# Rounding of the last block's weights moved from VectorE and GpSimd together to VectorE alone

## The chip, the cores and the metric

One Trainium2 chip; the program runs on all 8 cores, and each core computes one of the 8 batch elements with its own copy of the weights. Nothing is exchanged between cores. The time is the device time of the slowest core, in microseconds; three runs of the kernel before are given. A core has five engines with a queue each: TensorE (PE), VectorE (DVE), ScalarE (ACT), GpSimd (POOL) and SyncE (SP), which issues nearly all DMAs. They meet at semaphores.

## The reference, cut to what matters

A decoder of four layers over x of 128 tokens by 512 per core. Each layer adds a gated attention and a gated feed-forward part, each on a layer norm of x. The last feed-forward part (of layer 3) rounds its weights to a small float with one scale per block of 32:

```python
def _quant_elem(x, mbits):
    e = jnp.floor(jnp.log2(jnp.maximum(jnp.abs(x), 2.0 ** (-30))))
    e = jnp.maximum(e, 0.0)
    step = jnp.exp2(e - mbits)
    return jnp.clip(jnp.round(x / step) * step, -max_norm, max_norm)
def _mx_quant(x, mbits):                       # x in blocks of 32
    amax = jnp.max(jnp.abs(xb), axis=-1, keepdims=True)
    scale = jnp.exp2(jnp.floor(jnp.log2(amax)) - 2)
    return _quant_elem(xb / scale, mbits) * scale
def _mx_linear(x, w):
    return jnp.matmul(_mx_quant(x, 3), _mx_quant(w, 1).T)
out = _mx_linear(silu(_mx_linear(x, w_gate)) * _mx_linear(x, w_up), w_down)
```

The three weights are 1376x512, 1376x512 and 512x1376. They do not depend on x, so they can be rounded at any time before the last block.

## The kernel before

**Stages.** The eight parts run one after the other, since each needs x of the one before. The first 220 us or so belong mostly to the layer 0 feed-forward part (Nf4), which dequantizes its own weights. From then on the parts are short chains between engines, and the weight rounding of the last block is spread among them.

**Pieces.** Class MxWeights cuts the three weights into 34 pieces: 22 of gate and up (128x512, the last two with 96 rows) and 12 of down (128x512, 128x512 and 128x352, four times). The elements of a block lie 16 apart in a row (by_block, by_element), so that the limit of each block can be read as a row of 16. For each piece SP loads it into one of 4 raw buffers; DVE takes the exponents (L1095), their maximum by block (L1097), three small products (L1099 to L1101) and the rounding constant ex (L1103); POOL adds ex to the weights and subtracts it again (L1206, L1210), which rounds them into one of 6 bf16 buffers; DVE clips from both sides (L1110, twice); PE transposes the piece (L1244) and ACT copies it out of PSUM (L1255, L1261).

**Order.** Each engine's order is written out by hand. On DVE, `mxw.steps(dve, range(a, b))` runs, for each piece p, first scaled(p) and then clipped(p - 1): DVE prepares one piece while POOL rounds the one before. N2 to N6 are 3, 3, 8, 24 and 26, the first piece after a given layer norm: pieces 0 to 2 fall into the end of Nf4, 3 to 7 into layer 1's feed-forward part, 8 to 23 into layer 2's attention, 24 and 25 into layer 2's feed-forward part, 26 to 33 into layer 3's attention. POOL's other work in this stretch is the power -1/2 of each layer norm (L178, L1859).

**What waits for what.** The load of piece p waits until piece p - 4 is rounded. `transposed(p)` on PE waits for both clips of p, and PE takes its queue in order, so whatever stands behind a transpose waits too. Three places matter: `mxw.transposes(pe, range(22, 23))` stands ahead of `kept_busy(chip, pe, 6, 60)` and f2.tensor (layer 2's feed-forward part); `range(25, 27)` ahead of `kept_busy(chip, pe, 3, 50)` and a3.scores; `range(29, 32)` ahead of `kept_busy(chip, pe, 6, 50)` and a3.output. kept_busy (L209) issues matmuls whose results nobody reads. a3.output waits as well for a3.divided on DVE (L1834, L1836), and a3.updated adds the result to x. In the last block itself f3.x_rounded does the same rounding on x, all on DVE (L1095 to L1110, with L1134 and L1136 as addition and subtraction).

Of the kernel before, what the change touches and what calls it, by code (L numbers as in the profile page):

```python
# [1146 lines left out]
class MxWeights:  # L1147
# [4 lines left out]
    def __init__(self, chip, region, nf4):  # L1152
        self.chip, sem, take = chip, chip.sem, region.take
        self.raw = [take(D) for _ in range(MX_RING)]
        self.out = [take(D, BF16) for _ in range(MX_OUT_RING)]
        nb = D // MXB
        self.am = [take(nb) for _ in range(2)]
        self.mlow = [take(nb) for _ in range(2)]
        self.lim, self.nlim = ([take(nb, BF16) for _ in range(2)] for _ in range(2))
        self.ex = [take(D) for _ in range(2)]  # L1160
        self.wgu = take(KT * BOTH, BF16).rearrange("p (k h) -> p k h", k=KT)
        self.wd = take(MT * D, BF16).rearrange("p (m d) -> p m d", m=MT)

# [4 lines left out]
        self.s_sub = sem("mxw_round_step")  # L1168
# [23 lines left out]

    def scaled(self, dve, p):
        _, r, c = self.piece(p)
        dve.wait_ge(self.s_wl[p % MX_RING], self.landed_before[p % MX_RING] + 16 * (p // MX_RING + 1))
        if p >= 2:
            dve.wait_ge(self.s_sub, 2 * (p - 1))
        mx_magic(self.chip.nc, dve, self.s_sc, 6 * p, self.raw[p % MX_RING][0:r, 0:c], self.ex[p % 2][0:r, 0:c],
                 *self.limits(p), 1)

    def rounded(self, pool, p):
        nc = self.chip.nc
        _, r, c = self.piece(p)
        src, ex = self.raw[p % MX_RING][0:r, 0:c], self.ex[p % 2][0:r, 0:c]
        pool.wait_ge(self.s_sc, 6 * p + 6)
        nc.gpsimd.tensor_tensor(src, src, ex, ALU.add).then_inc(self.s_sub, 1)  # L1206
        pool.wait_ge(self.s_sub, 2 * p + 1)
        if p >= MX_OUT_RING:
            pool.wait_ge(self.s_t, p - MX_OUT_RING + 1)
        nc.gpsimd.tensor_tensor(self.out[p % MX_OUT_RING][0:r, 0:c], src, ex, ALU.subtract).then_inc(self.s_sub, 1)  # L1210

    def clipped(self, dve, p):
        _, r, c = self.piece(p)
        dve.wait_ge(self.s_sub, 2 * p + 2)
        dve.wait_ge(self.s_sc, 6 * p + 6)
# [793 lines left out]
def build_program(nc, args, out):  # L2009
    with ExitStack() as ctx:  # L2010
# [14 lines left out]
        with nc.Block() as block:  # L2025
# [51 lines left out]
            def _(pool):  # L2077
# [271 lines left out]
            def _(dve):  # L2349
# [117 lines left out]
                mxw.clipped(dve, MxWeights.PIECES - 1)  # L2467
# [77 lines left out]
```

## Time and profile before

| | |
|---|---|
| three runs, slowest core | 452.95, 454.33, 454.79 us (median 454.33) |
| span of the profiled execution, slowest core (core 5) | 459.3 us |
| spans of its eight cores | 448.4 to 459.3 us |
| busy on core 5 | PE 382.7, DVE 399.5, ACT 205.5, POOL 109.4 us |

The profiled execution is not one of the three runs, and its own time as a run is not given; its span on core 5 already exceeds all three runs, so the span is compared with spans and the runs with runs. Core 0 (451.7 us) is read beside core 5 where the two differ. "Busy" counts the time in which an engine has an instruction under way; "idle before" is the time it stood before an instruction, with the one that ended it. The instruction durations overlap a little (a small operation of 0.17 us is followed by the next after 0.08 us), so costs are read from start to start.

### The profile page before, as it was taken

Reading aid. Unit: us, or ns where it says so; the run is one execution under the profiler, and the core shown is the slowest. Engines: PE = TensorE matmul, PEld = TensorE weight load, DVE = VectorE, ACT = ScalarE, POOL = GpSimd, SP = SyncE. Lnnn points to the kernel's source line nnn. Section 1 sums busy time; section 2 is a strip of 40 time slices with the busy share of each in tenths; the row PEclk is TensorE's granted clock in tenths of the full one; section 3 lists DMA queues with packets and bytes.
Section 4 is the critical chain, followed back from the end, with each engine's and each line's share of the span. In section 5 each row is a group of like instructions: output and inputs, shape, how many; then the busy total and the mean of one; then the engine's idle time right before and its main releaser. Section 6 shows DMA issues by size and latency. Waiting matters only on the chain.

```text
span 459.3 us, 7551 instructions; the slowest of 8 cores (448.4 to 459.3 us)
## 1 busy us (share of the span) xinstructions
PE 382.7 (83%) x2821; PEld 247.8 (54%) x2821; DVE 399.5 (87%) x655; ACT 205.5 (45%) x656; POOL 109.4 (24%) x110
## 2 busy tenths in 40 slices
PE   3689889798898999998887792849966998958997
PEld 3435435355564566656675492723423768626865
DVE  4699989999997899898388999999999779998592
ACT  3266785979998998941210121204401111220210
POOL 2500000100000000004224544435525336243040
PEclk9757999989998999999798997959998788876888
DMA  5600932022102100205433762243111104100000
GB/s 114 231 17 13 311 108 71 0 70 69 37 34 69 44 15 1 69 1 206 133 166 121 208 210 60 80 151 131 41 39 46 46 2 100 33 16 1 1 1 23
DMA packets 15814, 35.51 MB, mean 77 GB/s; under 512 B 3105, under 2 KB 5025, under 8 KB 14882
## 3 DMA queue, kind: packets, MB, share of 16 engines
q1 hardware_dynamic: 15634, 31.89, 22.4%
q10 hardware_dynamic: 144, 3.15, 1.9%
q8 instruction: 22, 0.36, 0.3%
q14 instruction: 14, 0.11, 0.1%
HBM read 33.65 MB, written 0.26 MB: 74 GB/s over the span
## 4 chain that ended last, share of the span: by engine, by line
PE 40%; DVE 33%; ACT 12%; issue 10%; DMA 2%; POOL 2%; SPq 1%; DVEq 0%; ACTq 0%; POOLq 0%
PE bank L353 16%; PE bank L209 8%; DVE region_nf L1097 6%; DVE region_nf L1095 6%; ACT region_nf L394 5%; DVE region_nf L1103 4%; DVE region_nf L1110 4%; ACT region_nf L305 3%; PE bank L443 3%; DVE region_nf L341 2%; DMA region_scratch<-in_mask 2%; PE bank L494 2%; PE bank L418 1%; DVE region_scratch L1454 1%; ACT region_nf L487 1%
## 5 line engine op out<-in xcount | busy, mean ns | idle before, releaser
L341 DVE TENSOR_SCALAR region_nf<-region_nf 128x1536 f16<-128x1536 f32 x157 | 138.8, 952 | 7.3 <-ACT region_nf L305 5.8
L353 PE MATMUL bank<-region_nf 128*128 128x512 f16 x495 | 128.4, 400 | 9.2 <-ACT region_nf L394 6.6
L1206 POOL TENSOR_TENSOR region_nf<-region_nf 128x512 f32<-128x512 f32 (+2 forms) x34 | 45.3, 1332 | 226.6 <-DVE region_nf L1103 226.6
L353 PEld LDWEIGHTS bank<-region_nf 128*128 128x128 f16 x495 | 47.5, 101 | 65.9 <-issue 13.7
L209 PE MATMUL bank<-ones,ident 128*128 128x128 bf16 x962 | 74.0, 246 | 1.9 <-POOL nf_shift L260 1.9
L209 PEld LDWEIGHTS bank<-ones,ident 128*128 128x128 bf16 x962 | 69.2, 113 | 7.1 <-issue 2.9
L305 ACT ACTIVATE region_nf<-region_nf,nf_rec 128x64 f32<-128x64 f32 x240 | 60.8, 405 | 7.6 <-DVE nf_rec L292 7.6
L1110 DVE TENSOR_TENSOR region_nf<-region_nf 128x512 bf16<-128x512 bf16 (+2 forms) x68 | 58.1, 854 | 2.0 <-POOL region_nf L1210 0.8
L394 ACT ACTIVATE region_nf<-bank,nf_absmax_scaled 128x64 f32<-128x64 f32 x238 | 49.6, 392 | 12.2 <-PE bank L353 7.7
L1210 POOL TENSOR_TENSOR region_nf<-region_nf 128x512 bf16<-128x512 f32 (+2 forms) x34 | 43.7, 1285 | 2.7
L1255 ACT COPY region_nf<-bank 128x512 bf16<-128x512 bf16 (+1 forms) x22 | 12.7, 575 | 59.1 <-PE bank L1244 59.1
L1097 DVE TENSOR_REDUCE region_nf<-region_nf 128x16 f32<-128x512 f32 (+2 forms) x34 | 33.5, 985 | 1.2
L1095 DVE TENSOR_SCALAR region_nf<-region_nf 128x512 uint32<-128x512 uint32 (+2 forms) x34 | 30.5, 897 | 0.1
L1244 PE MATMUL bank<-ident,region_nf 128*128 128x128 bf16 (+2 forms) x132 | 14.6, 239 | 15.6 <-DVE region_nf L1110 12.9
L178 POOL TENSOR_TENSOR ln_rstd<-ln_meanvar,minus_half 128x1 f32<-128x1 f32 x8 | 5.5, 692 | 81.6 <-DVE ln_meanvar L173 81.6
L1244 PEld LDWEIGHTS bank<-ident,region_nf 128*128 128x128 bf16 (+2 forms) x132 | 10.0, 107 | 27.2 <-DVE region_nf L1110 18.7
L443 PEld LDWEIGHTS bank<-h_tr,region_nf 128*128 128x128 f32 (+1 forms) x176 | 22.4, 189 | 2.9 <-issue 0.5
L1103 DVE SCALAR_TENSOR_TENSOR region_nf<-region_nf 128x512 f32<-128x512 f32 (+2 forms) x34 | 22.6, 665 | 0.0
L443 PE MATMUL bank<-h_tr,region_nf 128*128 128x128 f32 (+1 forms) x176 | 22.5, 275 | 0.0
L283 DVE TENSOR_REDUCE nf_absmax<-region_nf 128x24 f32<-128x1536 f32 x11 | 19.2, 1747 | 3.7 <-DMA region_nf<-in_l_w 3.7
L1261 ACT COPY region_nf<-bank 128x512 bf16<-128x512 bf16 (+1 forms) x12 | 6.2, 516 | 25.9 <-PE bank L1244 25.9
L1371 PE MATMUL bank<-region_scratch 96*128 96x256 bf16 x16 | 3.7, 337 | 15.5 <-DVE region_scratch L1454 8.3
(273 smaller groups left out, 513.7 us busy)
## 6 DMA issues: line engine op xcount, KB each, us to landing
region_nf<-in_l_w SPq DMA_DIRECT2D x30, 256.0 KB, 3.7
region_nf<-in_l_wq ACTq DMA_DIRECT2D x1, 3072.0 KB, 11.8
region_nf<-in_l_wo SPq DMA_DIRECT2D x4, 768.0 KB, 5.2
region_nf<-in_l_w_gate SPq DMA_DIRECT2D x10, 256.0 KB, 2.7
region_nf<-in_l_w_up SPq DMA_DIRECT2D x10, 256.0 KB, 2.9
region_nf<-in_l_w_down SPq DMA_DIRECT2D x8, 256.0 KB, 2.9
region_l<-in_l_worg SPq DMA_DIRECT2D x1, 1024.0 KB, 9.7
region_l<-in_l_down SPq DMA_DIRECT2D x1, 1024.0 KB, 12.6
```

Of the source, the lines that this page charges most:

```text
L209: chip.nc.tensor.matmul(chip.bank(bank)[:, 0:P], chip.ident16[:, :], chip.ones16[:, :], start=True, stop=True, skip_group_check=True)
L305: op = self.chip.nc.scalar.activation(self.blocks(c)[:, g, :], self.blocks(c)[:, g, :], ACT.Copy, scale=self.rec[:, c % 2, g:g + 1])
L341: self.chip.nc.vector.tensor_scalar(side, self.raw[c % RAW_RING], BOUNDS[i], step, ALU.is_le if i < ZERO else ALU.is_gt, ALU.mult).then_in ...
L353: mm = self.chip.nc.tensor.matmul(self.chip.bank(5 + j), self.fold[:, i, :], self.sides[at % SIDE_RING][:, j * D:(j + 1) * D], start=(i == ...
L394: op = self.chip.nc.scalar.activation(to[:, 64 * g:64 * g + 64], self.chip.bank(5 + j)[:, 64 * g:64 * g + 64], ACT.Copy, scale=self.ams[:, ...
L443: mm = self.chip.nc.tensor.matmul(self.gate_or_up(m, w), self.wt[n % WT_RING][:, k, 0:r], self.chip.h_t[:, k, :], start=(k == 0), stop=(k ...
L1095: nc.vector.tensor_scalar(ex.bitcast(U32), src.bitcast(U32), EXPO, None, ALU.bitwise_and).then_inc(s, 1)
L1097: nc.vector.tensor_reduce(am, by_block(ex), AX.X, ALU.max).then_inc(s, 1)
L1103: nc.vector.scalar_tensor_tensor(out=by_element(ex), in0=by_element(ex), scalar=1.5 * 2.0 ** (23 - mbits), in1=per_element(mlow), op0=ALU. ...
L1110: nc.vector.tensor_tensor(by_element(out), by_element(out), per_element(limit), op).then_inc(s, 1)
L1206: nc.gpsimd.tensor_tensor(src, src, ex, ALU.add).then_inc(self.s_sub, 1)
L1210: nc.gpsimd.tensor_tensor(self.out[p % MX_OUT_RING][0:r, 0:c], src, ex, ALU.subtract).then_inc(self.s_sub, 1)
```

## The change

POOL is left out of the weight rounding. On DVE a piece is now done from end to end before the next begins: block_limits takes the maximum of the absolute weights by block straight from the raw piece, and then the exponent of these 16 maxima (L1199, L1202; one small operation more than before) and the three products; scaled takes the exponents of all elements, makes ex and adds it; rounded subtracts; clipped clips. So 2 operations of the full width come to DVE for each piece and 2 leave POOL. The semaphore s_sub counts one step for a piece, given by the subtraction, and the loads wait for it as before. The clips of piece p no longer stand behind scaled(p + 1).

```diff
-            sp.wait_ge(self.s_sub, 2 * (p - MX_RING + 1))
+            sp.wait_ge(self.s_sub, p - MX_RING + 1)
...
+    def block_limits(self, dve, p):
...
+        nc.vector.tensor_reduce(am, by_block(self.raw[p % MX_RING][0:r, 0:c]), AX.X, ALU.max, apply_absolute_value=True)\
+            .then_inc(self.s_sc, 1)
+        dve.wait_ge(self.s_sc, at + 1)
+        nc.vector.tensor_scalar(am.bitcast(U32), am.bitcast(U32), EXPO, None, ALU.bitwise_and).then_inc(self.s_sc, 1)
+        dve.wait_ge(self.s_sc, at + 2)
+        nc.vector.tensor_scalar(mlow, am, 0.25 * 1.5 * 2.0 ** 22, None, ALU.mult).then_inc(self.s_sc, 1)
...
     def scaled(self, dve, p):
...
+        nc.vector.tensor_scalar(ex.bitcast(U32), src.bitcast(U32), EXPO, None, ALU.bitwise_and).then_inc(self.s_sc, 1)
+        dve.wait_ge(self.s_sc, at + 6)
+        nc.vector.scalar_tensor_tensor(out=by_element(ex), in0=by_element(ex), scalar=1.5 * 2.0 ** 22,
+                                       in1=per_element(self.limits(p)[1]), op0=ALU.mult, op1=ALU.max).then_inc(self.s_sc, 1)
+        dve.wait_ge(self.s_sc, at + 7)
+        nc.vector.tensor_tensor(src, src, ex, ALU.add).then_inc(self.s_sc, 1)
+
+    def rounded(self, dve, p):
...
+        dve.wait_ge(self.s_sc, 8 * p + 8)
         if p >= MX_OUT_RING:
-            pool.wait_ge(self.s_t, p - MX_OUT_RING + 1)
-        nc.gpsimd.tensor_tensor(self.out[p % MX_OUT_RING][0:r, 0:c], src, ex, ALU.subtract).then_inc(self.s_sub, 1)
+            dve.wait_ge(self.s_t, p - MX_OUT_RING + 1)
+        self.chip.nc.vector.tensor_tensor(self.out[p % MX_OUT_RING][0:r, 0:c], self.raw[p % MX_RING][0:r, 0:c],
+                                          self.ex[p % 2][0:r, 0:c], ALU.subtract).then_inc(self.s_sub, 1)
...
         for p in pieces:
+            self.block_limits(dve, p)
             self.scaled(dve, p)
-            if p:
-                self.clipped(dve, p - 1)
+            self.rounded(dve, p)
+            self.clipped(dve, p)
...
                 ln_rstd(chip, pool, 1)
-                for p in range(0, N2):
-                    mxw.rounded(pool, p)
                 ln_rstd(chip, pool, 2)
...
                 mxw.steps(dve, range(N6 + 7, MxWeights.PIECES))
-                mxw.clipped(dve, MxWeights.PIECES - 1)
                 a3.updated(dve)
```

On DVE, in layer 3's attention, this is what stood around a3.divided before: piece 32's preparation with the clips of piece 31, the division (L1834, L1836), and then piece 33.

```order
L1103 SCALAR_TENSOR_TENSOR region_nf<-region_nf 128x512
L1110 TENSOR_TENSOR region_nf<-region_nf 128x512 x2
L1834 RECIPROCAL region_scratch<-bank 128x512
L1836 TENSOR_TENSOR region_scratch<-bank,region_scratch 128x512
L1095 TENSOR_SCALAR region_nf<-region_nf 128x352
```

In the changed kernel the same place reads as follows (L1854 and L1856 are the division under its new line numbers).

```order
L1217 SCALAR_TENSOR_TENSOR region_nf<-region_nf 128x512
L1220 TENSOR_TENSOR region_nf<-region_nf 128x512
L1228 TENSOR_TENSOR region_nf<-region_nf 128x512
L1110 TENSOR_TENSOR region_nf<-region_nf 128x512 x2
L1854 RECIPROCAL region_scratch<-bank 128x512
L1856 TENSOR_TENSOR region_scratch<-bank,region_scratch 128x512
L1199 TENSOR_REDUCE region_nf<-region_nf 128x11
```

The clips ahead of the division are now those of piece 32 itself, and those of piece 31 stand a whole piece further up; addition and subtraction of piece 32 have come ahead of the division.

At the end of layer 3's attention DVE had piece 33's preparation, the clips of piece 32 and those of piece 33, and then a3.updated (L1841).

```order
L1103 SCALAR_TENSOR_TENSOR region_nf<-region_nf 128x352
L1110 TENSOR_TENSOR region_nf<-region_nf 128x512 x2
L1110 TENSOR_TENSOR region_nf<-region_nf 128x352 x2
L1841 SCALAR_TENSOR_TENSOR x_res<-bank,tanh_g,x_res 128x512
L169 BN_STATS ln_stats<-x_res 128x6
```

Now it has piece 33 alone there, with its addition and subtraction (L1861 is a3.updated).

```order
L1217 SCALAR_TENSOR_TENSOR region_nf<-region_nf 128x352
L1220 TENSOR_TENSOR region_nf<-region_nf 128x352
L1228 TENSOR_TENSOR region_nf<-region_nf 128x352
L1110 TENSOR_TENSOR region_nf<-region_nf 128x352 x2
L1861 SCALAR_TENSOR_TENSOR x_res<-bank,tanh_g,x_res 128x512
L169 BN_STATS ln_stats<-x_res 128x6
```

The two clips of piece 32 have left this place, and the addition and subtraction of piece 33 have come.

## Rows read from the trace of the kernel before

**Rows 1.** The page: busy tenths of VectorE in 40 slices of the span.

```profile
DVE  4699989999997899898388999999999779998592
```

**Rows 2.** Span and mean granted TensorE clock of two cores.

```profile
core 0: 451.7 us, clock 0.928
...
core 5: 459.3 us, clock 0.883
```

**Rows 3.** The chain that ended last on core 5: start us, us, what.

```profile
356.61 5.25 PE bank L209 x60
```

**Rows 4.** Core 5, DVE in order of time: start us, us; pieces back to back.

```profile
267.56 1.49 DVE L1095 TENSOR_SCALAR region_nf<-region_nf 128x512 uint32<-128x512 uint32 x1
...
270.38 0.69 DVE L1103 SCALAR_TENSOR_TENSOR region_nf<-region_nf 128x512 f32<-128x512 f32 x1
270.98 1.83 DVE L1110 TENSOR_TENSOR region_nf<-region_nf 128x512 bf16<-128x512 bf16 x2
272.73 1.49 DVE L1095 TENSOR_SCALAR region_nf<-region_nf 128x512 uint32<-128x512 uint32 x1
```

**Rows 5.** Core 5, DVE in order of time, last layer norm and f3.x_rounded.

```profile
425.59 0.18 DVE L171 BATCH_NORM_AGGREGATE ln_meanvar<-ln_stats 128x2 f32<-128x6 f32 x1
425.80 0.15 DVE L173 TENSOR_SCALAR ln_meanvar<-ln_meanvar 128x1 f32<-128x1 f32 x1
...
427.45 0.43 DVE L1095 TENSOR_SCALAR region_scratch<-h_norm 128x512 uint32<-128x512 uint32 x1
...
429.92 0.69 DVE L1134 TENSOR_TENSOR h_norm<-h_norm,region_scratch 128x512 f32<-128x512 f32 x1
430.64 0.69 DVE L1136 TENSOR_TENSOR region_scratch<-h_norm,region_scratch 128x512 bf16<-128x512 f32 x1
431.37 0.88 DVE L1110 TENSOR_TENSOR region_scratch<-region_scratch 128x512 bf16<-128x512 bf16 x2
```

**Rows 6.** The page's costliest groups: busy us, mean ns | idle before, releaser.

```profile
L1206 POOL TENSOR_TENSOR region_nf<-region_nf 128x512 f32<-128x512 f32 (+2 forms) x34 | 45.3, 1332 | 226.6 <-DVE region_nf L1103 226.6
...
L1110 DVE TENSOR_TENSOR region_nf<-region_nf 128x512 bf16<-128x512 bf16 (+2 forms) x68 | 58.1, 854 | 2.0 <-POOL region_nf L1210 0.8
...
L1210 POOL TENSOR_TENSOR region_nf<-region_nf 128x512 bf16<-128x512 f32 (+2 forms) x34 | 43.7, 1285 | 2.7
...
L1095 DVE TENSOR_SCALAR region_nf<-region_nf 128x512 uint32<-128x512 uint32 (+2 forms) x34 | 30.5, 897 | 0.1
```

**Rows 7.** Core 5, DVE groups by line and form: casts in layer 2's attention.

```profile
L1454 DVE CAST region_scratch<-region_scratch 96x512 bf16<-96x512 f32 x4 | 5.9, 1482 | 0.0
```

**Rows 8.** Core 5, DVE in order of time: waits behind pieces 0, 24 and 25.

```profile
206.28 1.93 DVE L407 TENSOR_TENSOR region_nf<-bank,nf_absmax_scaled 128x512 f32<-128x512 f32 x3 [0.69 <-issue]
209.68 0.29 DVE L459 TENSOR_TENSOR region_nf<-bank,region_nf 128x128 f32<-128x128 f32 x1 [1.47 <-ACT region_nf L452]
...
364.51 0.17 DVE L1569 TENSOR_REDUCE f_neg_max<-bank 128x1 f32<-128x8 f32 x1 [1.68 <-PE bank L1546]
...
372.02 0.75 DVE L1596 SCALAR_TENSOR_TENSOR x_res<-bank,tanh_g,x_res 128x512 f32<-128x512 f32 x1 [1.14 <-PE bank L1555]
```

**Rows 9.** Core 0, DVE in order of time: behind piece 24, a3.divided, a3.updated.

```profile
362.05 0.17 DVE L1569 TENSOR_REDUCE f_neg_max<-bank 128x1 f32<-128x8 f32 x1 [1.06 <-PE bank L1546]
...
413.31 0.69 DVE L1836 TENSOR_TENSOR region_scratch<-bank,region_scratch 128x512 f32<-128x512 f32 x1
...
418.73 0.74 DVE L1841 SCALAR_TENSOR_TENSOR x_res<-bank,tanh_g,x_res 128x512 f32<-128x512 f32 x1
```

**Rows 10.** Core 0, PE in order of time: a3.output.

```profile
414.72 3.65 PE L1798 MATMUL bank<-region_l,region_scratch 128*128 128x512 f32 x8
```

**Rows 11.** Core 0 by stretch: length, busy us of PE, PEld, DVE, ACT, POOL, granted clock, DMA share, GB/s.

```profile
404.00:410.00 6.00, 0.34 (x3) 0.20 (x3) 5.90 (x10) 0.53 (x2) 3.48 (x4) 0.72 0.00 0
410.00:415.00 5.00, 4.94 (x55) 4.91 (x56) 4.93 (x5) 0.59 (x1) 1.13 (x1) 0.65 0.02 3
415.00:419.00 4.00, 3.59 (x12) 1.45 (x10) 3.08 (x10) 0.37 (x1) 2.04 (x2) 1.00 0.00 0
```

More of the change, by code:

```diff
@@ L1167, in __init__ @@
         self.s_sc = sem("mxw_scale_step")
-        self.s_sub = sem("mxw_round_step")
+        self.s_sub = sem("mxw_rounded")
         self.s_clip = sem("mxw_clip_step")
@@ L1191, in limits @@
         return [t[p % 2][0:r, 0:c // MXB] for t in (self.am, self.mlow, self.lim, self.nlim)]
-    def scaled(self, dve, p):
[L1194 to L1202, printed above, removed]
+    def block_limits(self, dve, p):
+        nc, at = self.chip.nc, 8 * p
+        _, r, c = self.piece(p)
+        am, mlow, lim, nlim = self.limits(p)
+        dve.wait_ge(self.s_wl[p % MX_RING], self.landed_before[p % MX_RING] + 16 * (p // MX_RING + 1))
+        nc.vector.tensor_reduce(am, by_block(self.raw[p % MX_RING][0:r, 0:c]), AX.X, ALU.max, apply_absolute_value=True)\
[4 more added lines that the diff above has]
+        nc.vector.tensor_scalar(mlow, am, 0.25 * 1.5 * 2.0 ** 22, None, ALU.mult).then_inc(self.s_sc, 1)
+        nc.vector.tensor_scalar(lim, am, 1.5, None, ALU.mult).then_inc(self.s_sc, 1)
+        nc.vector.tensor_scalar(nlim, am, -1.5, None, ALU.mult).then_inc(self.s_sc, 1)
@@ L1203, in rounded @@
+    def scaled(self, dve, p):
+        nc, at = self.chip.nc, 8 * p
         _, r, c = self.piece(p)
         src, ex = self.raw[p % MX_RING][0:r, 0:c], self.ex[p % 2][0:r, 0:c]
-        pool.wait_ge(self.s_sc, 6 * p + 6)
-        nc.gpsimd.tensor_tensor(src, src, ex, ALU.add).then_inc(self.s_sub, 1)
-        pool.wait_ge(self.s_sub, 2 * p + 1)
+        if p >= 2:
+            dve.wait_ge(self.s_sub, p - 1)
+        nc.vector.tensor_scalar(ex.bitcast(U32), src.bitcast(U32), EXPO, None, ALU.bitwise_and).then_inc(self.s_sc, 1)
[4 more added lines that the diff above has]
+        nc.vector.tensor_tensor(src, src, ex, ALU.add).then_inc(self.s_sc, 1)
@@ L1208, in rounded @@
+    def rounded(self, dve, p):
+        _, r, c = self.piece(p)
+        dve.wait_ge(self.s_sc, 8 * p + 8)
         if p >= MX_OUT_RING:
-            pool.wait_ge(self.s_t, p - MX_OUT_RING + 1)
-        nc.gpsimd.tensor_tensor(self.out[p % MX_OUT_RING][0:r, 0:c], src, ex, ALU.subtract).then_inc(self.s_sub, 1)
+            dve.wait_ge(self.s_t, p - MX_OUT_RING + 1)
+        self.chip.nc.vector.tensor_tensor(self.out[p % MX_OUT_RING][0:r, 0:c], self.raw[p % MX_RING][0:r, 0:c],
+                                          self.ex[p % 2][0:r, 0:c], ALU.subtract).then_inc(self.s_sub, 1)
@@ L1212, in clipped @@
     def clipped(self, dve, p):
         _, r, c = self.piece(p)
-        dve.wait_ge(self.s_sub, 2 * p + 2)
-        dve.wait_ge(self.s_sc, 6 * p + 6)
+        dve.wait_ge(self.s_sub, p + 1)
+        dve.wait_ge(self.s_sc, 8 * p + 8)
         mx_clipped(self.chip.nc, dve, self.s_clip, 2 * p, self.out[p % MX_OUT_RING][0:r, 0:c], *self.limits(p)[2:])
```

10 lines of the change are left out of this document (removed).

## The prediction

> **What bounds the kernel now.** The busy slices of VectorE are read first: from the middle of the span, where the rounding of the last block's weights lies among layers 1 to 3, most digits are 9 [rows 1]. So DVE sets the time there, and what the change puts on it lies on the path unless DVE waited in that place anyway. The clock comes next, because two kinds of core are in the execution: core 5, the slowest, and core 0, 7.6 us shorter with a higher granted clock [rows 2]. On core 5 part of the chain is PE's, for example the 60 unused matmuls behind the transpose of piece 22 [rows 3]; on core 0 the same places are nearly DVE's alone. Then the order of time on DVE for pieces that follow one another. One piece takes 272.73 - 267.56 = 5.17 us [rows 4]. Two of its items are too long for what they do: the exponent operation takes 1.49 us and the two clips together 1.83 us, where the same forms, in f3.x_rounded with GpSimd idle, take 0.43 and 0.88 us [rows 5]. The difference, 1.06 and 0.95 us, is what the GpSimd addition and subtraction hold up on DVE.
>
> **The rule on this.** The rows say that 2.01 us a piece are lost while GpSimd works 1.33 + 1.29 = 2.62 us [rows 6]. The Trainium skill (SBUF — State Buffer, Who interferes with whom) says that a GpSimd instruction and a DVE instruction with two SBUF inputs, or in a two-port mode, exclude each other for the whole length of the one that came first. If every GpSimd microsecond were lost on DVE, the change would give back 34 x 2.62 = 89 us of which only some 53 are found in the rows; the trace agrees with the blocking and not with that sum, because part of the GpSimd work falls on reductions, PSUM operations and waits.
>
> **What the change removes.** GpSimd's 34 additions and 34 subtractions go, and with them the hold-ups on DVE. (a) Clips: all but the last pair stood beside a GpSimd operation, 33 pairs, 0.95 us each, a little less for the narrow pieces: 30.5 us. As a check, the whole group is 58.1 us [rows 6], and 34 free pairs at 0.88 or less leave some 29. (b) Exponents: 30.5 us in all [rows 6], less 34 at 0.43 or less (14 us): 16.5 us. (c) Casts of layer 2's attention: 5.9 us [rows 7] against 4 x 0.43, which I take from the exponent form as the nearest row of one input and this width: 4.2 us, and one wider cast that waits likewise, 1.1 us. (d) The wait for the last subtraction, 0.8 us [rows 6]. Sum 53.1 us.
>
> **What it adds.** For a piece of 512 columns f3.x_rounded shows nearly the whole new chain: from 427.45 to the end of the second clip, 432.25, 4.80 us; 0.07 less because the next piece does not wait for that clip (270.98 + 1.83 against 272.73 in [rows 4]): 4.73 us. The reduction now reads the raw weights and comes first, with the same stride. I price its absolute value at nothing; the bound on the other side is 0.1 us a piece, the largest spread that a reduction of this form could hide in a stretch of 1.05. New is one small operation on the 16 maxima, on which the products wait. The nearest row is the layer norm's small operation, whose successor starts 0.21 us later [rows 5]; it lies between 0.08 (nobody waits) and 0.21, and I take 0.20. A new piece is 4.93 us. A piece before without any hold-up is 5.17 - 1.06 - 0.95 = 3.16 us. So 1.77 us are added, 30 times; for the four narrow pieces I take 1.45, by the width of the two full operations. Sum 53.1 + 5.8 = 58.9 us. Of the 1.77, the addition and the subtraction are 0.72 each from start to start [rows 5].
>
> **Net, and what of it is hidden.** DVE gains 58.9 - 53.1 = 5.8 us of work. Where pieces follow each other, a piece is shorter by 0.24 us than before (4.93 against 5.17), so layer 2's attention, with 16 pieces and 13 hold-ups beside those of the clips, comes out shorter by some 0.8 us. Behind a piece with no such neighbour it is longer by 0.8. Hidden is piece 0 (1.8 us), which ends ahead of waits of 0.69 and 1.47 us [rows 8]: L407 comes late, but L459 does not. Piece 24 has a wait of 1.06 us behind it on core 0 [rows 9], which hides the 0.6 us that it and its neighbour become longer. That leaves 5.8 - 1.8 - 0.6 = 3.4 us on a core like core 0; piece by piece through the trace I get 3.1.
>
> **Then a3.output.** Its matmuls started at 414.72 on core 0 [rows 10], just behind the 50 unused ones, and 0.7 us after a3.divided was done (413.31 + 0.69 [rows 9]). Pieces 26 to 32 make the division 1.7 us later: 415.7 us on the old scale. The unused matmuls stand behind the transpose of piece 31, whose clips now come a whole piece earlier, so PE has done them by about 411 and then idles for almost 5 us. Before, PE had 0.34 us of work between 404 and 410, the clock was 0.72 there and 0.65 in the five microseconds after, and 1.00 after that [rows 11]. So the output's matmuls probably begin at half clock, 1.2 GHz. If it comes back within some 2.4 us of work, as there (0.35 x 5 us is 3.5 us of half clock, part of it idle), 1.2 us are lost of which 1.0 shows, for DVE reaches a3.updated 0.2 later than an undisturbed output would. Bounds: nothing, and 3.65 us if all eight ran at half clock. Sum for core 0: 3.1 + 1.0 = 4.1 us.
>
> **On a core like core 5** PE has been the later one. Piece 22 is clipped 4.9 us before the end of its stage, so the 60 matmuls (5.25 us [rows 3]) no longer stand ahead of layer 2's feed-forward part. The waits of 1.68 and 1.14 us for them [rows 8] take up pieces 24 and 25, and the part ends 1.3 us earlier instead of 0.5 later; the output there had 1.5 us to spare. Together 1.0 us is left.
>
> **Loads** cost nothing: the subtraction of piece p - 4 ends three pieces, some 15 us, ahead of piece p's reduction. If one of SP's other waits ate that cover, DVE would wait for a load behind it.
>
> **The profiled execution and the runs.** Its own span would go from 459.3 to 460.3 on core 5, and core 0 from 451.7 to 455.8. The runs (median 454.33) are shorter than core 5's span, so I take them to be nearer to core 0: 0.8 x 4.1 + 0.2 x 1.0 = 3.5 us, which makes 457.8 us.
>
> **Rivals.**
> 1. *Forecast*: slower, 457.8 us, own range 456.7 to 459.2. For it: [rows 4, 5, 9]. Chance 0.55.
> 2. *PE was the bound*: the runs' slowest core is like core 5 and its slack takes most. 454.3 + 1.0 = 455.3 us. For it: [rows 3, 8]; against it: a span of 459.3 is outside the runs. Chance 0.23.
> 3. *The clock costs more*: all of a3.output at half clock (3.65 instead of 1.0), or the same at the scores of layer 3, where the 50 unused matmuls also come earlier and a gap follows. 454.3 + 3.1 + 3.1 = 460.5 us. Chance 0.13.
> 4. *Faster*: transposes released a piece earlier. Three blocks of unused matmuls (60, 50 and 50) stand behind pieces 22, 26 and 31; were PE the bound behind all three, at most 2.6, 3.5 and 1.5 us would come back, 7.6 in all, against 3.4 added: 450.1 us. It decides from 3.4 + 2.3 = 5.7 us on. Against it: DVE has almost no wait in two of the three places. Chance 0.07.
> The Trainium skill (TensorE: Matmul & The Clock Gate, Why this matters for your kernels) advises against leaving PE idle between bursts of matmuls, which speaks against taking PE's late work away from ahead of a3.output. The trace agrees: the clock was 0.65 after the idle stretch [rows 11].
>
> **How the numbers follow.** 0.5% (2.3 us) is about what can be told from no change. Slower than 456.6 us are rival 1, rival 3 and little of rival 2: 0.69. Within: rival 2 and the low tail of rival 1: 0.24. Faster: 0.07. The price of the small operation and of the absolute value (0.08 to 0.21, 0 to 0.1) moves 34 pieces by -4 to +3 us. The range goes from 454.0 to 460.9 us and leaves out rival 4, the end of rival 3 and a rest.
>
> **What would show it.** Right: a piece of 4.9 us from reduction to reduction; exponents at 0.43 and clips at 0.44 us everywhere; casts L1454 (now another line) at 0.43 us; layer 2's attention shorter by under 1 us, layer 1's feed-forward part (five pieces) longer by 5 x 0.82 less two and a half hold-ups of 1.06, 1.5 us; PE idle for some 5 us ahead of a3.output. Wrong: a piece under 4.8 us (every 0.1 us is up to 3 us); hold-ups that stay without GpSimd; DVE waits for a load; or a layer 2 feed-forward part that gets shorter on every core.

## The result, and the profile after

The changed kernel takes 460.36 us, the median of 4 runs (459.16 to 461.07), against 454.31 us (452.95 to 454.79, 4 runs) of the kernel before on the same chip: a ratio of 1.0132, 95% interval 1.0109 to 1.0155. It is slower by 6.0 us (5.0 to 7.0). The forecast was 457.8 us; the direction and the range held, the size was short by 2.6 us. Some executions of a kernel are in a slower state, in which the cores of one die have a lower clock; times and ratios here and below are of the other executions.

First the busy slices of VectorE on the page of the changed kernel, and two rows of its cores; they answer to [rows 1] and [rows 2].

```profile
DVE  5799989999988899899388899999999869998683
...
core 0: 454.9 us, clock 0.921
...
core 5: 457.9 us, clock 0.906
```

DVE is still the engine that is nearly always busy. Core 5, 7.6 us behind core 0 before, is 3.0 us behind it now, and the stages in which pieces are rounded are equally long on all cores to within 0.7 us. That core 5 has come nearer is not the change's doing. In the profiled execution of the kernel before, cores 4 and 5 had a granted clock of 0.80 to 0.81 from 360 us on, where core 0 had 1.00 in the same stretches: the 120 unused matmuls ahead of the last block took 8.05 us on these two cores and 6.86 on the other six. In the changed kernel's execution they took 6.86 us on all eight; in that of e9 below, which has the change too, they took 8.05 us on two cores again. As far as these executions show, this second kind of core belongs to an execution and not to a kernel.

The page's groups for the rounding, which answer to [rows 6]: busy us, mean ns of one | idle before and its releaser.

```profile
L1199 DVE TENSOR_REDUCE region_nf<-region_nf 128x16 f32<-128x512 f32 (+2 forms) x34 | 33.2, 977 | 0.1
L1110 DVE TENSOR_TENSOR region_nf<-region_nf 128x512 bf16<-128x512 bf16 (+2 forms) x68 | 28.3, 417 | 2.3
...
L1217 DVE SCALAR_TENSOR_TENSOR region_nf<-region_nf 128x512 f32<-128x512 f32 (+2 forms) x34 | 22.9, 673 | 1.2
L1228 DVE TENSOR_TENSOR region_nf<-region_nf 128x512 bf16<-128x512 f32 (+2 forms) x34 | 22.8, 672 | 1.2
L1220 DVE TENSOR_TENSOR region_nf<-region_nf 128x512 f32<-128x512 f32 (+2 forms) x34 | 22.8, 672 | 1.2
```

The 68 clips fell from 58.1 to 28.3 us without a line of them changed, the 34 exponent operations from 30.5 to 13.9, and the two GpSimd groups are gone. Addition and subtraction, 45.3 + 43.7 us on GpSimd, are 22.8 + 22.8 us on DVE.

One piece in the order of time on DVE of core 0 (start us, us), beside [rows 4]:

```profile
270.71 1.01 DVE L1199 TENSOR_REDUCE region_nf<-region_nf 128x16 f32<-128x512 f32 x1
271.76 0.17 DVE L1202 TENSOR_SCALAR region_nf<-region_nf 128x16 uint32<-128x16 uint32 x1
271.97 0.17 DVE L1204 TENSOR_SCALAR region_nf<-region_nf 128x16 f32<-128x16 f32 x1
...
272.20 0.42 DVE L1215 TENSOR_SCALAR region_nf<-region_nf 128x512 uint32<-128x512 uint32 x1
...
274.83 0.88 DVE L1110 TENSOR_TENSOR region_nf<-region_nf 128x512 bf16<-128x512 bf16 x2
275.64 0.68 DVE L1478 CAST region_scratch<-region_scratch 96x1024 bf16<-96x1024 f32 x1
```

From the reduction to what follows the clips, 275.64 - 270.71 = 4.93 us: the forecast to two decimals. The exponent operation is 0.42 (forecast 0.43), the clips 0.88 for two, the step from the new small operation to its successor 0.21 (0.20), and the absolute value is free (1.01 us, where the reduction without it takes 1.02, in e3 below).

**Where the 6 us are.** The additions to x_res cut the program into stages. This table, worked out from their starts, gives the length of each in us, for core 0 and for all eight cores of the profiled executions:

| stage | before, core 0 | before, all | after, all | difference on core 0 |
|---|---|---|---|---|
| layer 1, feed-forward part | 28.6 | 28.6 to 28.9 | 30.4 to 30.5 | +1.9 |
| layer 2, attention | 95.7 | 95.6 to 95.7 | 94.5 to 94.6 | -1.2 |
| layer 2, feed-forward part | 14.2 | 13.1 to 16.0 | 16.6 to 17.3 | +2.4 |
| layer 3, attention | 50.3 | 50.3 to 52.1 | 53.0 to 53.6 | +2.8 |
| last block | 29.8 | 29.8 to 32.0 | 29.7 to 29.8 | -0.1 |

Core 0 had the kernel before at its best in layer 3's attention, as only core 3 did; the others took 51.1 to 52.1 us. So the kernel before pays for the clock as well. The 50 unused matmuls ahead of its a3.output took 4.37 to 5.37 us, where 50 of them take 2.96 at full clock in e2 below, and in the last block three cores took 30.7 us. What follows is the difference between two kernels that both lose to the clock, read on core 0.

The stage ahead of these, layer 0's feed-forward part, in which pieces 0 to 2 are rounded, is 142.4 us on core 0 before and 142.2 after: all three pieces are hidden, for DVE waits 3.50 us for PE at its end (2.40 before). The stage after it, layer 1's attention, which holds no piece, varies from core to core in both kernels (7.4 to 9.8 before, 7.4 to 9.5 after).

Layer 2's feed-forward part was to grow by 0.5. PE of core 0 there (start us, us, and in brackets the idle time ahead with its releaser), first before, then after:

```profile
354.56 5.14 PE L209 MATMUL bank<-ones,ident 128*128 128x128 bf16 x60
359.54 0.61 PE L195 MATMUL bank<-ident,h_norm 128*128 128x128 f32 x4
360.82 1.19 PE L1546 MATMUL bank<-region_nf,h_tr 128*128 128x136 f32 x8 [0.67 <-ACT h_tr L202]
361.95 1.12 PE L1549 MATMUL bank<-region_l,ones_f 1*128 1x512 f32 x2
363.00 3.70 PE L1551 MATMUL bank<-region_nf,h_tr 128*128 128x512 f32 x8
```

```profile
347.75 3.51 PE L209 MATMUL bank<-ones,ident 128*128 128x128 bf16 x60
355.52 0.66 PE L195 MATMUL bank<-ident,h_norm 128*128 128x128 f32 x4 [4.25 <-DVE h_norm L188]
356.85 2.18 PE L1566 MATMUL bank<-region_nf,h_tr 128*128 128x136 f32 x8 [0.67 <-ACT h_tr L202]
358.95 2.07 PE L1569 MATMUL bank<-region_l,ones_f 1*128 1x512 f32 x2
360.96 6.36 PE L1571 MATMUL bank<-region_nf,h_tr 128*128 128x512 f32 x8
```

The 60 unused matmuls start 6.8 us earlier. Of this, 1.9 us are the whole stage being earlier; the other 4.9 come from their place behind the transpose of piece 22, whose clips no longer wait behind the next piece's first half. PE then idles for 4.25 us, and the same three groups take 2.18 + 2.07 + 6.36 = 10.61 us instead of 6.01. The clock and the wait that follows, on the same core after the change (a stretch of the windows view: length, busy us of PE, PEld, DVE, ACT, POOL, granted clock, DMA share, GB/s; then DVE):

```profile
357.00:369.00 12.00, 11.64 (x25) 5.38 (x25) 9.18 (x31) 0.53 (x2) 0.00 (x0) 0.61 0.11 28
```

```profile
368.95 0.75 DVE L1616 SCALAR_TENSOR_TENSOR x_res<-bank,tanh_g,x_res 128x512 f32<-128x512 f32 x1 [1.90 <-PE bank L1575]
```

The clock was 0.61 over 12 us, against 1.00 before, from 360 to 370 us: mostly at the lower of its two levels, 1.2 GHz. Of the 4.6 us that PE lost, DVE's own work hid 2.7, and 1.90 show (1.85 to 2.55 over the eight cores).

The second place is a3.output. On core 0 PE reads there, answering to [rows 10], and DVE's wait for it:

```profile
408.01 4.25 PE L209 MATMUL bank<-ones,ident 128*128 128x128 bf16 x50
416.51 5.40 PE L1818 MATMUL bank<-region_l,region_scratch 128*128 128x512 f32 x8 [4.25 <-DVE region_scratch L1856]
```

```profile
421.95 0.75 DVE L1861 SCALAR_TENSOR_TENSOR x_res<-bank,tanh_g,x_res 128x512 f32<-128x512 f32 x1 [1.54 <-PE bank L1818]
```

The forecast had an idle stretch of almost 5 us and 1.2 us lost; it is 4.25 us and 1.75 us are lost, of which 1.54 show. Before, core 0 had no such wait ahead of a3.updated, and other cores up to 1.01 us. On core 1, the slowest, both places stand in the chain of work that ended last (start us, us, what):

```profile
359.51 2.18 PE bank L1566 x8
...
363.69 6.49 PE bank L1571 x8
...
419.37 6.01 PE bank L1818 x8
```

### The profile page after: what moved, and what is told of

Same layout as the page of the kernel before. It is cut to its first block, busy times and chain, and to the rows that moved or that the text cites. A ratio compares the mean times of both kernels' runs of the same rounds, so it can differ in the third digit from the quotient of the medians.

```text
span 458.4 us, 7553 instructions; the slowest of 8 cores (453.1 to 458.4 us)
## 1 busy us (share of the span) xinstructions
PE 378.6 (83%) x2821; PEld 242.1 (53%) x2821; DVE 401.3 (88%) x757; ACT 205.7 (45%) x656; POOL 20.2 (4%) x42
## 4 chain that ended last, share of the span: by engine, by line
DVE 45%; PE 33%; ACT 12%; issue 5%; POOL 2%; DMA 2%; SPq 1%; DVEq 0%; ACTq 0%; POOLq 0%
PE bank L353 14%; DVE region_nf L1199 6%; ACT region_nf L394 5%; DVE region_nf L1110 5%; DVE region_nf L1228 5%; DVE region_nf L1217 4%; DVE region_nf L1220 4%; ACT region_nf L305 3%; DVE region_nf L341 3%; PE bank L443 2%; PE bank L209 2%; DVE region_nf L1215 2%; PE bank L1435 2%; PE bank L494 2%; DMA region_scratch<-in_mask 2%
## 5 line engine op out<-in xcount | busy, mean ns | idle before, releaser
L353 PEld LDWEIGHTS bank<-region_nf 128*128 128x128 f16 x495 | 47.3, 101 | 66.2 <-issue 14.2
L209 PE MATMUL bank<-ones,ident 128*128 128x128 bf16 x962 | 66.5, 230 | 1.9 <-POOL nf_shift L260 1.9
L209 PEld LDWEIGHTS bank<-ones,ident 128*128 128x128 bf16 x962 | 61.9, 104 | 6.6 <-issue 2.1
L1199 DVE TENSOR_REDUCE region_nf<-region_nf 128x16 f32<-128x512 f32 (+2 forms) x34 | 33.2, 977 | 0.1
L1110 DVE TENSOR_TENSOR region_nf<-region_nf 128x512 bf16<-128x512 bf16 (+2 forms) x68 | 28.3, 417 | 2.3
L1228 DVE TENSOR_TENSOR region_nf<-region_nf 128x512 bf16<-128x512 f32 (+2 forms) x34 | 22.8, 672 | 1.2
L1220 DVE TENSOR_TENSOR region_nf<-region_nf 128x512 f32<-128x512 f32 (+2 forms) x34 | 22.8, 672 | 1.2
L1373 PE MATMUL bank<-h_tr,region_nf 128*96 128x128 f32 x128 | 15.9, 286 | 0.0
L1373 PEld LDWEIGHTS bank<-h_tr,region_nf 128*96 128x96 f32 x128 | 15.3, 174 | 0.0
```

The costliest lines, as they stand in the source:

```text
L209: chip.nc.tensor.matmul(chip.bank(bank)[:, 0:P], chip.ident16[:, :], chip.ones16[:, :], start=True, stop=True, skip_group_check=True)
L353: mm = self.chip.nc.tensor.matmul(self.chip.bank(5 + j), self.fold[:, i, :], self.sides[at % SIDE_RING][:, j * D:(j + 1) * D], start=(i == ...
L1110: nc.vector.tensor_tensor(by_element(out), by_element(out), per_element(limit), op).then_inc(s, 1)
L1199: nc.vector.tensor_reduce(am, by_block(self.raw[p % MX_RING][0:r, 0:c]), AX.X, ALU.max, apply_absolute_value=True)\
L1220: nc.vector.tensor_tensor(src, src, ex, ALU.add).then_inc(self.s_sc, 1)
L1228: self.chip.nc.vector.tensor_tensor(self.out[p % MX_OUT_RING][0:r, 0:c], self.raw[p % MX_RING][0:r, 0:c], self.ex[p % 2][0:r, 0:c], ALU.su ...
```

## The experiments

Each is the changed kernel with the edit shown. "Before" is the kernel before, run beside it on the same chip.

**e1: PE kept busy ahead of layer 2's feed-forward part.**

```diff
                 mxw.transposes(pe, range(22, 23))
-                kept_busy(chip, pe, 6, 60)
+                kept_busy(chip, pe, 6, 128)
```

> The changed kernel with 128 instead of 60 unused matmuls ahead of layer 2's feed-forward part. Theory A (the part is late because TensorE starts it at half clock after 4.3 us of idling): the granted clock stays near 1.00 there, L1571 x8 takes 3.7 instead of 6.4 us, the part (x update to x update) takes 14.7 instead of 16.6 us and the time falls by 1.9 us, to 458.4 us, ratio to the kernel before 1.009. Theory B (VectorE's longer pieces are the whole cost): no change, ratio 1.013.

Measured: 459.63 us, ratio 1.0097 (1.0058 to 1.0136). PE of core 0:

```profile
350.42 7.31 PE L209 MATMUL bank<-ones,ident 128*128 128x128 bf16 x128
358.19 0.66 PE L195 MATMUL bank<-ident,h_norm 128*128 128x128 f32 x4 [0.46 <-DVE h_norm L188]
...
361.70 3.70 PE L1571 MATMUL bank<-region_nf,h_tr 128*128 128x512 f32 x8
```

The stage is 14.6 to 14.7 us on all cores, 0.5 above core 0's 14.2 of before. That is the forecast's +0.5; the other 1.9 were the clock, and matmuls whose results nobody reads take it away. On three cores L1571 still took 5.40 us, which DVE's own work hid. Layer 3's attention, which the edit does not touch, went from 53.0 to 53.6 us to 52.6 to 53.3 on six cores and 54.9 and 55.1 on two, where a3.output took 6.39 and 6.45 us. The whole kernel's gain over the changed one, 1.0097 against 1.0132, is within the intervals.

**e2: PE kept busy in three places.** e1, and:

```diff
-                    kept_busy(chip, pe, 5, 16)
+                    kept_busy(chip, pe, 5, 56 if unit == 1 else 16)
...
-                kept_busy(chip, pe, 6, 50)
+                kept_busy(chip, pe, 6, 118)
                 a3.output(pe)
```

> As e1_warm_ffn2, and also 118 instead of 50 unused matmuls ahead of a3.output and 56 instead of 16 after the second unit of layer 3's scores. Theory A: a3.output takes 3.7 us instead of 5 to 6, so another 1.0 to 1.5 us beside the 1.9: 457.2 us, ratio 1.006; what is then left against the kernel before (some 2.9 us) is VectorE's. Theory B: no change, ratio 1.013.

Measured: 458.49 us, ratio 1.0078 (1.005 to 1.0106). a3.output takes 3.65 us on core 0 and 3.70 on the others. Layer 3's attention is 51.2 to 51.8 us, except on core 7, 53.3, where the clock fell behind another idle stretch, ahead of layer 3's transposed h: the 26 unused matmuls there took 2.98 us instead of 1.61 and the 32 matmuls L1750 4.88 instead of 3.79. The last block, untouched too, takes 30.7 us on four cores instead of 29.7. On core 0, behind 2.17 us of idle PE, 16 unused matmuls that take 1.06 us at full clock took 1.91:

```profile
435.77 0.61 PE L1933 MATMUL bank<-ident,region_scratch 128*128 128x128 bf16 x4 [2.17 <-DVE region_scratch L1110]
436.18 1.91 PE L209 MATMUL bank<-ones,ident 128*128 128x128 bf16 x16
```

**e9: that idle stretch filled too.** e2, and:

```diff
                 mxw.transposes(pe, range(23, 25))
-                kept_busy(chip, pe, 6, 50)
+                kept_busy(chip, pe, 6, 80)
```

> This is e2 with 80 instead of 50 unused matmuls behind the transpose of piece 24 (30 x 0.059 = 1.8 us of the 2.98 us of idle PE there). Theory A (what is left of the clock's cost in e2 is the one or two cores whose queries run at half clock behind that idle stretch, 53.3 us for layer 3's attention on core 7 against 51.2 us): all cores at 51.2 to 51.8 us, L1750 x32 3.79 us everywhere, the slowest core's time lower by up to 1 us on average: 457.7 us, 1.006 to 1.008 of the kernel before. Theory B (the work itself, 58.9 us added against 53.1 returned, is what is left): no less than 457.5 us whatever PE does, for e2 stands at 458.5. Both say that it stays slower than the kernel before; a result under 456 us would say that the clock's cost and not the added work made the change slow.

Measured: 457.70 us, ratio 1.0066 (1.0035 to 1.0098). L1750 is 3.79 us and the stage 51.2 to 51.7 on all eight cores, as both clauses of theory A had it. So with these stretches filled the change costs +3.0 us (1.6 to 4.5), where the forecast's sum of work alone was 3.1, and about 3 of the measured 6.0 us came from the clock in these places. This split is an estimate. The last block of e9 is at 29.7 us on one core only, at 30.6 to 30.8 on five and at 31.8 on the two with the lower clock, so some clock cost is left in it, as it is in the kernel before. Between the cores that the clock slowed least in these five stages, core 2 here and core 0 before, the difference is 2.0 us: +1.8, -1.2, +0.5, +1.0 and -0.1.

**e3: the order of the head of a piece as before.** Exponents first and the maximum over them, without the operation L1202; all of it still on DVE without GpSimd:

```diff
-        nc.vector.tensor_reduce(am, by_block(self.raw[p % MX_RING][0:r, 0:c]), AX.X, ALU.max, apply_absolute_value=True)\
-            .then_inc(self.s_sc, 1)
-        dve.wait_ge(self.s_sc, at + 1)
-        nc.vector.tensor_scalar(am.bitcast(U32), am.bitcast(U32), EXPO, None, ALU.bitwise_and).then_inc(self.s_sc, 1)
...
+        mx_magic(nc, dve, self.s_sc, 7 * p, src, ex, *self.limits(p), 1)
```

> The changed kernel with the old order at the head of a piece, all on VectorE: exponents of all elements first, then their maximum by block, so the small operation on the 16 maxima is gone. Theory A (VectorE sets the pace, that small operation costs 0.20 us a piece from start to start): a piece takes 4.73 instead of 4.93 us, about 27 of the 34 pieces show it, the time falls by 5 us to 455.3 us, ratio 1.002. Theory B (the small operation is hidden): a piece stays at 4.93 us, ratio 1.013.

Measured: 454.04 us, ratio 0.997 (0.9928 to 1.0012). Core 1, DVE:

```profile
268.18 0.42 DVE L1095 TENSOR_SCALAR region_nf<-region_nf 128x512 uint32<-128x512 uint32 x1
268.64 1.02 DVE L1097 TENSOR_REDUCE region_nf<-region_nf 128x16 f32<-128x512 f32 x1
269.69 0.17 DVE L1099 TENSOR_SCALAR region_nf<-region_nf 128x16 f32<-128x16 f32 x1
...
272.11 0.88 DVE L1110 TENSOR_TENSOR region_nf<-region_nf 128x512 bf16<-128x512 bf16 x2
272.91 0.42 DVE L1095 TENSOR_SCALAR region_nf<-region_nf 128x512 uint32<-128x512 uint32 x1
```

A piece is 272.91 - 268.18 = 4.73 us, 0.20 less. The one operation on 16 values, which has the whole piece waiting behind it, costs up to 34 x 0.20 = 6.8 us, which is as much as the whole slowdown; the ratios of the changed kernel and of e3 differ by 0.0162, or 7.4 us. Not all of it is that operation in place: on core 0 the five stages are 5.5 us shorter, of which layer 1's feed-forward part and layer 2's attention give 1.2 and 3.3 us, as 5 and 16 pieces should, while layer 2's feed-forward part is longer, at 17.4 or 17.5 us on six cores (15.9 on two). Without that operation, taking the sums off GpSimd shows no loss: the interval holds 1.

**e6: e3 with PE kept busy in the same three places** (124, 56 and 115 unused matmuls).

> e3_max_of_exponents with the longer blocks of unused matmuls of e2_warm_all (124, 115, 56). If piece price and clock are two separate costs, they add: layer 2's feed-forward part goes from 17.4 to 14.4 us and a3.output loses its half clock, some 4 us below e3_max_of_exponents; 450.5 us where the kernel before has 454.3, ratio 0.989. If VectorE alone set the time in e3_max_of_exponents, nothing is gained and the ratio stays 0.997.

Measured: 452.95 us, ratio 0.9951 (0.9923 to 0.9979), short of what was expected. The stages of the profiled execution, which took 456.26 us, tell why. Layer 3's attention is 49.7 and 49.8 us on cores 7 and 0, and 51.2 to 53.6 on the others. It is these six on which the transposes of h come out of an idle stretch at 1.12 us or 1.11 instead of 0.66. Core 1, windows and PE:

```profile
367.00:372.00 5.00, 3.12 (x53) 2.98 (x53) 3.47 (x10) 0.54 (x2) 1.09 (x2) 1.00 0.02 7
372.00:376.00 4.00, 3.23 (x28) 3.17 (x29) 3.77 (x10) 0.59 (x1) 0.00 (x0) 0.57 0.00 0
```

```profile
372.77 1.12 PE L195 MATMUL bank<-ident,h_norm 128*128 128x128 f32 x4 [2.54 <-DVE h_norm L188]
```

**e10: e6 with that stretch filled.**

```diff
-                kept_busy(chip, pe, 6, 50)
+                kept_busy(chip, pe, 6, 84)
```

> This is e6 with 84 instead of 50 unused matmuls behind the transpose of piece 24, which fills all but 0.5 us of the 2.54 us in which PE idled there. Theory A (e6 fell short of its expected 450.5 us because PE comes out of that idle stretch at half clock: L195 x4 at 1.12 instead of 0.66 us on six cores, and layer 3's attention then takes 51.2 to 53.6 us instead of 49.7): L195 0.66 us and the stage 49.7 to 50.3 us on all cores, and the kernel at 451.0 us, 0.990 of the kernel before. Theory B (the variation between cores comes from elsewhere, as from each core's own loads): the stage varies from 49.7 to 53.6 us as in e6 and the kernel stays at 453.2 us, 0.995.

Measured: 450.80 us, ratio 0.9893 (0.985 to 0.9936). Layer 3's attention is 49.7 or 49.8 us on all eight cores. Core 1:

```profile
367.41 0.66 PE L195 MATMUL bank<-ident,h_norm 128*128 128x128 f32 x4 [0.65 <-DVE h_norm L188]
```

The idle stretch of 2.5 us was the cause of the spread, and the time is theory A's (451.0 expected). The gain in time over e6 is less sure than the stages: the two intervals overlap a little.

**e4: GpSimd given work that nobody reads.** The changed kernel with two additions a piece on GpSimd, of a constant to itself, into a tile that nothing reads, released by the piece's product (L1219 in this kernel):

```diff
+            pool.wait_ge(self.s_sc, 8 * p + 7)
+            nc.gpsimd.tensor_tensor(a, c, c, ALU.add).then_inc(self.s_unused, 1)
+            pool.wait_ge(self.s_unused, 2 * p + 1)
+            nc.gpsimd.tensor_tensor(a, c, c, ALU.add).then_inc(self.s_unused, 1)
```

> The changed kernel, and beside it GpSimd adds a constant tile to itself, twice for each piece (128x384, float32, results nobody reads), from the moment the rounding constant is ready. Theory A (a GpSimd operation holds VectorE's operations up, whatever its data): some of addition, subtraction, clips become longer by 0.5 to 1.1 us, about 1.0 to 2.0 us a piece, and the time rises by 30 to 60 us. Theory B (in the kernel before VectorE only waited for GpSimd's results): no duration changes and the time stays at 460 us.

Measured in one execution: 493.22 us, 33 above the changed kernel. Core 3, DVE, then GpSimd:

```profile
292.04 0.69 DVE L1222 TENSOR_TENSOR region_nf<-region_nf 128x512 f32<-128x512 f32 x1
292.76 1.20 DVE L1230 TENSOR_TENSOR region_nf<-region_nf 128x512 bf16<-128x512 f32 x1
294.00 1.39 DVE L1110 TENSOR_TENSOR region_nf<-region_nf 128x512 bf16<-128x512 bf16 x2
```

```profile
292.15 1.26 POOL L1254 TENSOR_TENSOR unused<-ones_f 128x384 f32<-128x384 f32 x1 [4.03 <-DVE region_nf L1219]
293.49 1.15 POOL L1256 TENSOR_TENSOR unused<-ones_f 128x384 f32<-128x384 f32 x1
```

The subtraction took 1.20 us instead of 0.69 and the clips 1.39 instead of 0.88: 0.51 us each, 1.02 a piece, and 34 x 1.02 = 34.7 us is about all of the 33. The stages say the same: the three with 5, 16 and 8 pieces grew by 5, by 16 to 19 and by 7 to 9 us, core by core. Nothing waited for GpSimd here, so a hold-up of this kind needs neither a wait for GpSimd's result nor shared data. The addition took its 0.69 us; it had begun 0.11 us ahead of GpSimd's. The Trainium skill (SBUF — State Buffer, Who interferes with whom) says that whichever of the two starts first keeps the shared ports for its whole instruction. The trace agrees in kind: the addition began first and was not held, and the subtraction began with 0.65 us of GpSimd's still to run (292.15 + 1.26 against 292.76) and lost 0.51. 2.41 us of GpSimd cost DVE 1.02 here and 2.62 us cost it 2.01 before [rows 6], so the price depends on what DVE has beside it.

**e5: the transpose of piece 23 ahead of the 60 unused matmuls.** It is meant to undo their early start, and adds no matmul:

```diff
-                mxw.transposes(pe, range(22, 23))
+                mxw.transposes(pe, range(22, 24))
                 kept_busy(chip, pe, 6, 60)
...
-                mxw.transposes(pe, range(23, 25))
+                mxw.transposes(pe, range(24, 25))
```

> The changed kernel with the transpose of piece 23 moved ahead of the 60 unused matmuls, so that they begin only when the stage before is nearly over, as they did before the change; no matmul is added. Theory A (the release of piece 22 a piece earlier moved these matmuls away from the layer norm and TensorE then idled): L1571 x8 is back at about 3.7 us, the part takes 14.7 us, time as e1_warm_ffn2 (ratio 1.010). Theory C (it was the number of matmuls in e1_warm_ffn2, not their place): the part stays at 16.6 us, ratio 1.013.

Measured: 460.56 us, ratio 1.0129 (1.0086 to 1.0173). L1571 came out as expected, at 3.70, and the stage near it, at 15.0 to 15.6 us (14.7 expected). But layer 3's attention went from 53.0 to 53.6 us up to 54.0 to 54.9, with a3.output at 6.2 to 6.7 us, where its eight matmuls are all in the trace, instead of 5.4 or 6.0, and the time is unchanged: a miss.

**e8: e5 with the later idle stretch filled**, 76 instead of 50 behind the transpose of piece 24.

> This is e5 with 76 instead of 50 unused matmuls behind the transposes of pieces 24 and 25 (26 x 0.059 us = 1.5 us of the 2.48 us that PE idled there). Theory A (the idle stretch ahead of layer 3's transposed h took e5's gain away, through a lower clock at the queries L1750 or the scores): the stage of layer 3's attention goes from 54.0 to 54.9 us back to 53.0 to 53.4, L1750 x32 takes 3.79 us on all cores, layer 2's feed-forward part stays at 15.0 to 15.6, and the kernel takes 459.0 us, 1.010 of the kernel before. Theory B (e5's loss is where its output begins, at 6.2 to 6.7 us for the eight matmuls L1818, and not in the idle stretch): the stage stays at 54 to 55 us and the kernel at 460.4, 1.013.

Measured: 460.60 us, ratio 1.0128 (1.0087 to 1.0169). L1750 is 3.79 us on all cores, so the stretch was filled, but layer 3's attention stays at 53.7 to 54.9: theory A is wrong as to the time, and B is only half of it. Core 0 by stretch (columns as above), among the scores and at a3.output:

```profile
391.00:397.00 6.00, 6.00 (x63) 5.35 (x60) 4.59 (x8) 0.00 (x0) 0.00 (x0) 0.50 0.06 20
...
419.00:425.00 6.00, 5.71 (x7) 2.39 (x8) 3.94 (x12) 0.00 (x0) 0.00 (x0) 0.53 0.00 1
```

PE ran at or near half clock in both, behind idle stretches of 2.79 and 4.11 us, where the changed kernel had 2.79 and 4.25 us, a clock of 0.76 from 389 to 396 and one of 0.72 from 415 to 421. Why like stretches cost more here is not settled.

**e7: three of the 34 pairs of sums back on GpSimd**, for pieces 19, 28 and 32, where DVE has long operations on PSUM to do meanwhile. Otherwise e6, with 124, 34 and 100 unused matmuls.

```diff
+ON_GPSIMD = (19, 28, 32)
...
+        if p in ON_GPSIMD:
+            return
...
+                mxw.rounded_on_gpsimd(pool, 19)
+                mxw.rounded_on_gpsimd(pool, 28)
+                mxw.rounded_on_gpsimd(pool, 32)
```

> e6_max_of_exponents_warm, with addition and subtraction of pieces 19, 28 and 32 back on GpSimd, where what follows on VectorE reads PSUM (divisions, maxima); their clips come behind these. Theory A (a GpSimd operation is free where VectorE's next operation does not need the shared path): each saves 1.45 us, the divisions and maxima keep their 3.35 and 4.86 us, and up to 4.3 us come off, 3 likely: 447.5 us, ratio 0.982. Theory B (GpSimd holds up whatever stands beside it): divisions or maxima get longer by 1 us or more and nothing is gained, ratio 0.989.

Measured: 447.29 us, ratio 0.9847 (0.9809 to 0.9885): better than both kernels. Core 0, GpSimd and then DVE, at piece 28 beside the score maxima and at piece 32 beside the division:

```profile
379.54 1.27 POOL L1211 TENSOR_TENSOR region_nf<-region_nf 128x512 f32<-128x512 f32 x1 [12.34 <-DVE region_nf L1104]
...
402.51 1.27 POOL L1211 TENSOR_TENSOR region_nf<-region_nf 128x512 f32<-128x512 f32 x1 [20.35 <-DVE region_nf L1104]
```

```profile
379.38 2.49 DVE L1836 TENSOR_REDUCE neg_max<-bank 128x4 f32<-128x512 f32 x4
...
402.35 3.35 DVE L1849 RECIPROCAL region_scratch<-bank 128x512 f32<-128x512 f32 x1
```

Four maxima in 2.49 us beside GpSimd, eight in 4.94 without it (e6), and the division 3.35 us in both: neither was held up. Layer 2's attention, with piece 19, is 89.6 to 89.7 us against 91.2 in e6.

**e11: e7 with the unused matmuls as the changed kernel has them** (60, 16 and 50).

> This is e7 with the unused matmuls as the changed kernel has them (60, 16 and 50 instead of 124, 34 and 100). It splits e7's gain. Theory A (both count: three pairs of sums off DVE give 3 x 1.45 = 4.3 us, a PE kept from half clock gives 2 to 3 us): 450.0 us, 0.989 of the kernel before, with layer 2's feed-forward part at 15.9 to 17.5 us instead of 14.3 and layer 3's attention at 48.5 to 50 us. Theory B (only the placement of the sums counts): 447.3 us, 0.985, as e7.

Measured: 448.05 us, ratio 0.9862 (0.9825 to 0.9898). Theory B is the nearer: the medians are 0.8 us apart, inside the intervals. Layer 2's feed-forward part is 16.4 to 16.6 us on six cores, but layer 3's attention is then 45.9 to 46.0, where the two cores with 14.2 and 14.3 have 47.2. So time lost at one place can come back in the next stage, and a stage by itself doesn't say what filling it is worth to the kernel.

## Why the prediction was right, and where it was short

- **DVE sets the time; GpSimd holds it up.** Right, and shown: the clips became 29.8 us shorter (forecast 30.5) and the exponents 16.6 (16.5) when GpSimd left, and e4 brings hold-ups back with work that nobody reads.
- **A new piece, 4.93 us.** Right, with each part of it. e3 shows that the small operation on the path costs 0.20 us a piece.
- **What comes back and what is added, 3.1 us net.** Near in the sum: 3.0 us (1.6 to 4.5) in e9, with some clock cost left in it, and 2.0 between the cores that the clock slowed least. In its parts, layer 1's feed-forward part grew by 1.9 (forecast 1.5), layer 2's attention shrank by 1.2 (0.8), and layer 2's feed-forward part, at full clock, grew by 0.5 (0.5). The forecast hid piece 0 alone, and pieces 1 and 2 were hidden too. That errors of both signs leave the sum so close is in part luck.
- **The clock.** This term was too small, and it is the step that failed: "Sum for core 0: 3.1 + 1.0 = 4.1 us". The share found by filling the stretches is 6.0 - 3.0 = 3.0 us, an estimate from two measured ratios. At a3.output the loss was expected and is 1.54 instead of 1.0. In layer 2's feed-forward part none was expected, and 1.90 us show there. The text on core 5 says that the 60 matmuls "no longer stand ahead" of this part; that they end early leaves PE idle there just as ahead of a3.output, and this was not carried on to the clock.
- **A core like core 5.** Wrong for the same reason: the part was to end 1.3 us earlier than its 16.0 us, and it takes 16.6. Its premise was wrong too: PE was 1.14 us late at the end of this part only on cores 4 and 5, the two with that execution's clock of 0.81, which the changed kernel's execution does not have. The weights of 0.8 and 0.2, which brought 4.1 down to 3.5 us, rested on that. Without them and with both clock losses the sum is 3.1 + 1.5 + 1.9 = 6.5 us, near the 6.0 measured.
- **The rivals.** Rival 3 (460.5 us) has the time and the kind of cause, but named the output or the scores as the place, and its clock term of 3.1 us doesn't follow from the 3.65 that it gives. Rivals 2 and 4 (455.3 and 450.1 us) are excluded by the interval.
- **Loads** cost nothing, as forecast: the reductions L1199 have 0.1 us of idle time ahead of them in all.

What stays open: why the clock costs more in e5's and e8's layer 3 than in the changed kernel, behind idle stretches of like length. Open too is how much of e9's 3.0 us is work, between the 2.0 that the stages show and the 4.5 that the interval allows; e2 and e9, of which one fills a stretch more, can't be told apart by their times, only by their stages.

## What to carry to other kernels

When an edit makes an engine's input ready earlier, look at what that engine does in the time that it gains: where TensorE idles for some microseconds between its last work and the next matmuls on the path, price these at half clock, in every such place and not only in the most visible one. Read more than one core of the kernel before: a core with a lower clock for a whole stretch of the execution says little about the kernel. On a path that one engine sets, count the small operations that it must wait out one by one: 0.20 us on 16 values, 34 times, were worth about as much as the whole slowdown, while moving two full operations of 0.69 us a piece off GpSimd and onto VectorE was paid for by the hold-ups that went. And before work is moved off GpSimd altogether, look for stretches in which VectorE reads PSUM: there, in the maxima and the division of e7, it held nothing up.

## What the runs showed of the hardware

- **The clock can fall with almost no idle time ahead.** In e2, core 1, PE idled 0.47 and 0.67 us between matmuls, and still:

```profile
362.00:364.00 2.00, 2.00 (x9) 1.11 (x8) 1.89 (x4) 0.00 (x0) 0.00 (x0) 0.93 0.00 0
364.00:366.00 2.00, 2.00 (x3) 0.71 (x3) 1.53 (x10) 0.27 (x1) 0.00 (x0) 0.50 0.56 153
```

  L1571 took 5.40 us there and on five other cores, and on cores 0 and 7 of the same execution 3.70. It cost nothing: the stage was 14.6 or 14.7 us on all, since DVE was the later one. A loss of 1.7 us was hidden, and one of 4.6 showed 1.9.
- **One idle stretch, two outcomes.** In e6, behind some 2.5 us of idle PE, six cores came out at half clock and two did not, which spread layer 3's attention from 49.7 to 53.6 us. With 0.65 us of idle time instead (e10), no core did.
- **Moving half clock isn't removing it.** e5 won 1.0 to 1.8 us in one stage, lost 0.9 to 1.9 in the next, and took the same time.
